# Six input buffers and three output buffers for the expert tiles of layer 1, and its constant fills on ScalarE

**Profiler page.** The page is one execution under the profiler, slowest core; times in us unless marked ns, Lnnn a source line. Parts: engine busy times, 40 slices in busy tenths (PEclk is TensorE's granted clock), DMA queues, the critical chain, the costliest instruction groups (busy, mean ns, idle before and its releaser), DMA issues. The chain is left out here.

```text
span 1546.6 us, 20608 instructions
## 1 busy us (share of the span) xinstructions
PE 1233.1 (80%) x6794; PEld 790.3 (51%) x6795; DVE 753.1 (49%) x1377; ACT 523.5 (34%) x1080; POOL 405.8 (26%) x443
## 2 busy tenths in 40 slices
PE   5799872999999999436989889978867777776587
PEld 2333331999999999422434344446433333333244
DVE  5567531665555664436766767436322222222236
ACT  1275530544343453002654547523111111111110
POOL 3224453332223330231211210011332333333310
PEclk9997665999999999866999999988977777777789
DMA  3412002133222330332353311026411111111124
GB/s 93 164 41 66 26 25 91 65 117 117 86 89 76 97 100 18 106 121 71 111 137 86 98 58 55 15 85 236 177 39 36 38 41 41 42 39 38 33 85 136
DMA packets 82557, 123.43 MB, mean 80 GB/s; under 512 B 17618, under 2 KB 54953, under 8 KB 82226
## 3 DMA queue, kind: packets, MB, share of 16 engines
q1 hardware_dynamic: 72018, 94.92, 19.0%
q0 software_dynamic: 10464, 27.52, 5.6%
HBM read 89.06 MB, written 35.39 MB: 80 GB/s over the span
## 5 line engine op out<-in xcount | busy, mean ns | idle before, releaser
L2047 PE MATMUL pg<-W,hold 128*128 x248 | 169.7, 822 | 14.2 <-ACT hold L2129 9.0
L1771 DVE TENSOR_REDUCE M<-S 128x2 f32<-128x1024 f32 x128 | 153.9, 1220 | 40.6 <-PE S L1390 36.5
L1675 ACT ACTIVATE PT<-S 128x512 f32<-128x512 f32 x256 | 138.8, 594 | 83.7 <-PE S L1414 81.7
L2254 DVE TENSOR_TENSOR hold<-pg,B 128x512 f32<-128x512 f32 x62 | 42.9, 692 | 231.2 <-PE pg L2047 231.2
L1970 POOL DMA_INDIRECT yk<-YS,target x62 | 62.8, 1013 | 252.8 <-DVE YS L2268 240.3
L1198 DVE TENSOR_TENSOR HTm0l<-HFm,HTm0h 128x320 fp32r<-128x320 f32 x128 | 121.9, 952 | 1.0
L222 POOL TENSOR_TENSOR w12l<-stage,w12h 128x1024 fp32r<-128x1024 f32 x28 | 67.9, 2423 | 199.6 <-ACT w12h L216 199.4
L2038 PE MATMUL pg<-ident,XS 128*128 128x128 f32 x124 | 30.6, 336 | 101.8 <-DMA XS<-xf,source 101.3
L1204 DVE TENSOR_TENSOR HFm<-Um,SGm 128x320 f32<-128x320 f32 x128 | 62.4, 487 | 79.5 <-ACT SGm L1167 79.2
L2148 ACT ACTIVATE hold<-hold 128x256 f32<-128x256 f32 x62 | 25.8, 417 | 208.4 <-DVE hold L2254 208.4
L1167 ACT ACTIVATE SGm<-Gm 128x320 f32<-128x320 f32 x128 | 55.9, 437 | 117.9 <-PE Um L1125 117.0
(11 more groups left out here) (275 smaller groups left out, 2630.9 us busy)
## 6 DMA issues: line engine op xcount, KB each, us to landing
stage<-in_W12T SPq DMA_DIRECT2D x32, 512.0 KB, 5.6
stage<-in_W3T SPq DMA_DIRECT2D x16, 512.0 KB, 3.8
W<-in_fc1T SPq DMA_DIRECT2D x2, 3840.0 KB, 24.7
KS<-scrk SPq DMA_DIRECT2D x96, 64.0 KB, 2.2
QS<-scrq SPq DMA_DIRECT2D x96, 64.0 KB, 2.2
W<-yk SPq DMA_DIRECT2D x16, 384.0 KB, 7.9
xs<-zeros POOLq DMA_DIRECT2D x10, 512.0 KB, 4.6
XSm<-xs SPq DMA_DIRECT2D x8, 640.0 KB, 4.9
```

The costliest lines, as they stand in the source:

```text
L1675: act.activation(PT[:, at % SLICES, 2 * hp + j, :], S2[:, j, :], ACT.Exp, scale=HP ** -0.5).then_inc(exp_done, 1)
L1771: dve.tensor_reduce(M[:, n % 3, at:at + 2 * TPB + 1:2 * TPB], out[:, :, :], AX.X, ALU.max).then_inc(S1.done(("max", c)), 1)
L2047: m = pe.matmul(H[:, c % 2, :], XST[:, c % 2, k, :], W1[:, k, bass.ds(e, 1), :], start=(k == 0), stop=(k == KD - 1))
```

**Starting point.**

- median of 3 runs: 1553.24 us (1551.42 to 1553.47)
- the profiled execution: 1548.32 us, span 1546.6 us
- TensorE matmul, busy: 1233.1 us (80%)
- VectorE, busy: 753.1 us (49%)
- ScalarE, busy: 523.5 us (34%)
- GpSimd, busy: 405.8 us (26%)
- mean granted clock of TensorE: 0.864 of full speed

**Task.**

```python
def _L1_ffn_ref(x, gate_w, fc1_w, fc1_b, geglu_mult, fc2_w, fc2_b, s_fc1_w, ...):
    E, TOPK = (15, 3)
    F, FS = 256, 512
    xt = x.reshape(-1, d)                       # 2048 tokens of 256
    scores = softmax(xt @ gate_w.T)
    topk_w, topk_idx = jax.lax.top_k(scores, TOPK)
    topk_w = topk_w / (jnp.sum(topk_w, axis=-1, keepdims=True) + 1e-20)
    comb = jnp.zeros((T, E)).at[jnp.arange(T)[:, None], topk_idx].add(topk_w)
    h = jnp.einsum('td,efd->etf', xt, fc1_w) + fc1_b[:, None, :]
    xh, g = (h[..., :F], h[..., F:])
    a = jax.nn.gelu(g, approximate=False) * xh * geglu_mult[:, None, :]
    yexp = jnp.einsum('etf,edf->etd', a, fc2_w) + fc2_b[:, None, :]
    y = jnp.einsum('etd,te->td', yexp, comb)
    hs = xt @ s_fc1_w.T + s_fc1_b
    xs, gs = (hs[..., :FS], hs[..., FS:])
    ys = (gelu(gs) * xs * s_geglu_mult) @ s_fc2_w.T + s_fc2_b
    return (y + ys).reshape(s, b, d)

# x: 4 x 512 x 256
x = x + _L0_xattn_ref(_layernorm(x), ctx, ctx, ...)     # 8 heads of 4
x = x + _L0_ffn_ref(_layernorm(x), ...)                 # 8 experts, top 2, capacity 640
x = x + _L1_xattn_ref(_layernorm(x), ctx, ...)          # 16 heads of 16
x = x + _L1_ffn_ref(_layernorm(x), ...)
return x
```

**Patch.** In `ffn1`, XS gets six buffers instead of four and YS three instead of four; the loop's body holds six tiles instead of four, and the first six tiles stand ahead of it. In `layer1`, VectorE no longer fills all of VA, KS and QS: it fills only the columns of VA that the values don't overwrite, in two instructions, and ScalarE fills the rows of KS and QS, slot 0 first and slots 1 to 3 in three later beats; the loads of a slot wait for that slot's fills. One wait of VectorE on `biased` is added after the tiles.

```diff
--- before.py
+++ after.py
@@ -1545,7 +1545,7 @@
                 sp.wait_ge(stored[i % PARTS1], 16 * (i // PARTS1 + 1))
                 wait(sp, s2_ready, 2 * BEATS1 * (n - SLOTS1 + 1))
                 if n < SLOTS1:
-                    sp.wait_ge(kones, 1)
+                    sp.wait_ge(kones, 4 * (n + 1))
                 dst, done = ((QS, q_loaded) if w == "q" else (KS, k_loaded))
                 for j in range(2):
                     for i, part in enumerate(TERMS1[w]):
@@ -1692,6 +1692,15 @@
 
             side = {"unit": keep_unit, "xnt": keep_xnt, "ont": keep_ont, "xft": keep_xft}
 
+            def fill_slot(n):
+
+                for buf, value in ((KS, 1.0), (QS, 0.0)):
+                    for r in (32, 96):
+                        act.activation(buf[r:r + 32, n, :, :], env.ones[r:r + 32, 0:1].unsqueeze(2).to_broadcast([32, 2, SEQ]),
+                                       ACT.Copy, scale=value).then_inc(kones, 1)
+
+            fill_slot(0)
+
             for t in range(T0, T_END):
                 s = t - LA
                 if t % BEATS1 == 1 and 1 <= t // BEATS1 <= NG1:
@@ -1700,6 +1709,8 @@
                     keep_out((s - 11) // BEATS1)
                 if 0 <= s < NC1:
                     exps(s)
+                if t in (-7, -6, -5):
+                    fill_slot(t + 8)
                 for name, b in tasks(t):
                     if name in side:
                         side[name](b)
@@ -1707,11 +1718,8 @@
         @block.vector
         def _(dve):
             link = Link(dve, chain)
-            dve.memset(VA[:, :, :, :, :], 1.0).then_inc(va_ones, 1)
-            dve.memset(KS[32:64, :, :, :].bitcast(F32), 1.0)
-            dve.memset(KS[96:128, :, :, :].bitcast(F32), 1.0)
-            dve.memset(QS[32:64, :, :, :].bitcast(F32), 0.0)
-            dve.memset(QS[96:128, :, :, :].bitcast(F32), 0.0).then_inc(kones, 1)
+            for i in range(2):
+                dve.memset(VA[:, i, :, :, HP:VW], 1.0).then_inc(va_ones, 1)
             stats_at = []
 
             def stats(b, i):
@@ -1752,8 +1760,8 @@
 
             def keep_v(b):
 
-                if b == 0:
-                    dve.wait_ge(va_ones, 1)
+                if b < 2:
+                    dve.wait_ge(va_ones, b + 1)
                 out = S1.full(dve, ("v", b))
                 if b >= 2:
                     dve.wait_ge(pv_done, TPB * GPB * (b - 1))
@@ -1865,8 +1873,8 @@
         GE, AT = share("GE1", [P, 2, SEQ]), share("AT1", [P, JS, SEQ])
         HB, GX, A = turns("HB1", [P, 2, 2 * FF1]), turns("GX1", [P, 2, FF1]), turns("A1", [P, 2, FF1])
         AX1, XST = turns("AX1", [P, 2, KF, P]), turns("XST1", [P, 2, KD, P])
-        DEEP = 4
-        XS, YS = sb("XS1", [P, DEEP, D]), sb("YS1", [P, DEEP, D])
+        DEEP, KEEP = 6, 3
+        XS, YS = sb("XS1", [P, DEEP, D]), sb("YS1", [P, KEEP, D])
         YK = W1[:, :, :, :].rearrange("p k e f -> p (k e f)")[:, 0:NT * K1 * D].rearrange("p (t k d) -> p t k d", t=NT, k=K1)
         pg, pw, ta = ps("pg1", [P, 4, SEQ]), ps("pw1", [P, 2, SEQ]), ps("ta1", [P, 2, SEQ])
         H, TP, Y, TA = pg[:, 0:2, :], pg[:, 2:4, :], pw, ta
@@ -1886,9 +1894,9 @@
         yk_loaded = [sem(f"yk_loaded{t}") for t in range(NT)]
         fetched, y_sent = env.fetched, env.y_sent
         block = ctx.enter_context(nc.Block())
-        HEAD = 4
+        HEAD = DEEP
         LOOPS = (TILES1 - HEAD) // DEEP
-        LAST_YS = {c: 16 * ((TILES1 - c + DEEP - 1) // DEEP) for c in range(DEEP)}
+        LAST_YS = {c: 16 * ((TILES1 - c + KEEP - 1) // KEEP) for c in range(KEEP)}
 
         def steps(eng, step):
 
@@ -1930,7 +1938,7 @@
             sp.dma_start(B2[:, :, :], ins["fc2_b"].partition_broadcast(P)).then_inc(b2_loaded, 16)
 
             sp.wait_ge(h_ready, TILES1)
-            for c in range(DEEP):
+            for c in range(KEEP):
                 sp.wait_ge(y_sent[c], LAST_YS[c])
             for t in range(NT):
                 sp.dma_start(YK[:, t, :, :], env.yk.rearrange("(k t p) d -> t p k d", k=K1, p=P)[t]).then_inc(yk_loaded[t], 16)
@@ -1969,8 +1977,8 @@
                 pool.wait_ge(y_done, j + 1)
                 pool.indirect_dma_start(
                     out=env.yk[:, :], out_offset=bass.IndirectOffsetOnAxis(ap=env.moves.target[:, j:j + 1], axis=0),
-                    in_=YS[:, j % DEEP, :], in_offset=None, bounds_check=K1 * TOK - 1, oob_is_err=False,
-                ).then_inc(y_sent[j % DEEP], 16)
+                    in_=YS[:, j % KEEP, :], in_offset=None, bounds_check=K1 * TOK - 1, oob_is_err=False,
+                ).then_inc(y_sent[j % KEEP], 16)
 
             pool.wait_ge(env.xf_stored, 16 * BATCH)
             pool.wait_ge(decoded, 1)
@@ -2263,9 +2271,9 @@
                 j = r * DEEP + c
                 e = dve.value_load(env.expert[0:1, bass.ds(j, 1)], min_val=0, max_val=E1 - 1)
                 dve.wait_ge(y_ready, j + 1)
-                if not (isinstance(r, int) and j < DEEP):
-                    dve.wait_ge(y_sent[c % DEEP], 16 * (r + c // DEEP))
-                dve.tensor_tensor(YS[:, c % DEEP, :], Y[:, c % 2, 0:D], B2[:, bass.ds(e, 1), :].squeeze(1), ALU.add).then_inc(y_done, 1)
+                if not (isinstance(r, int) and j < KEEP):
+                    dve.wait_ge(y_sent[c % KEEP], 16 * (r * (DEEP // KEEP) + c // KEEP))
+                dve.tensor_tensor(YS[:, c % KEEP, :], Y[:, c % 2, 0:D], B2[:, bass.ds(e, 1), :].squeeze(1), ALU.add).then_inc(y_done, 1)
 
             def step(r, c):
                 j = r * DEEP + c
@@ -2282,6 +2290,7 @@
             dve.wait_ge(y_ready, TILES1)
             for c in range(FRONT):
                 dve.wait_ge(shared_done, TPB * (c + 1))
+            dve.wait_ge(biased, BATCH)
             for s in final:
                 if s[0] == "in":
                     shared_gate(s[1], s[2])
@@ -2325,7 +2334,7 @@
         env.wt1, env.moves = sb("wt1", [P, K1, NT]), Moves(sb)
         env.eps = sb("eps", [P, 1])
         env.xf_stored, env.shared_loaded = sem("xf_stored"), sem("shared_loaded")
-        env.fetched, env.y_sent = ([sem(f"{n}{i}") for i in range(4)] for n in ("fetched", "y_sent"))
+        env.fetched, env.y_sent = ([sem(f"{n}{i}") for i in range(m)] for n, m in (("fetched", 6), ("y_sent", 3)))
         env.filled_rows = sem("filled_rows")
         env.scattered_rows = [sem(f"scattered_rows{b}") for b in range(BATCH)]
         env.gathered = [sem(f"gathered{i}") for i in range(GDEEP)]
```

**Predicted.** The prediction took a loop of waits, neither an engine nor the memory, to bound the expert tiles. From 1553 us it took 156 for the tiles and 11 for the start of layer 1: 1386 us, range 1366 to 1425.

**After the run.** The kernel now needs 12.5% less time.

| | before | after |
|---|---|---|
| median of 8 runs | 1552.81 us (1550.66 to 1554.41) | 1359.2 us (1353.35 to 1362.53) |
| ratio, 95% interval | | 0.8748 (0.873 to 0.8766) |
| span of the profiled execution | 1546.6 us | 1350.5 us |
| first turn of a tile to the first product of the shared expert behind the tiles | 1105.23 to 1494.17: 388.9 us | 1093.03 to 1298.13: 205.1 us |
| from there to the end of the span | 52.4 us | 52.4 us |

The change is faster by 193.6 us. In the two traces the spans differ by 196.1 us: the tiles take 183.8 us less, they start 12.2 us earlier, and what follows them is as long as before.

A forecast was written before the change was run, and what follows sets the result against it.

The forecast's parts named there:

- the loop of waits: Expert tiles before the change: neither an engine nor the memory limits, but a loop of waits, 6.26 us a tile.
- Three steps of TensorE: Expert tiles: three steps of 3.2 us between a tile's output and the dependent turn, 9.6 us, cover 4.27 us and handing over.
- The clock was said to stay up: Expert tiles: with the wait gone, the falls of TensorE's clock go too; granted clock before was 0.78.
- Three output buffers: Expert tiles: three output buffers are enough, since a scatter has three steps to land.
- the start of layer 1: Start of layer 1: VectorE's fills held back the split of the first keys by 11.6 us; about 11 us go.
- The step that failed: Expert tiles: 3.65 us a tile and 6 us to fill the pipe, 232 us instead of 388, 156 less.
- TensorE's work: Expert tiles: TensorE's work at full clock is 270.67 x 0.78 / 62 = 3.4 us a tile.
- A quarter of a microsecond more: Expert tiles: estimate of 3.65 us a tile over TensorE's 3.4, with GpSimd and VectorE, including their waits, near 3.1.
- The 6 us for filling: Expert tiles: 6 us to fill the pipe, added to 3.65 us a tile.
- The counter case: Expert tiles: clock stays at half rate, a step takes 6.4 us, tiles and filling 403 us, time 1557 us.

**Why the forecast was right in its causes and wrong in one size.**

**The main cause.** In the kernel before, GpSimd's program fetched the rows of tile j+5 only behind the send of tile j, which waits for that tile's output. From that output to the landed rows 4.9 us pass (0.8 us to the send, 1.0 for the send, 0.3 to the fetch, 2.8 from its issue to the landing), and TensorE had less than 2 us of other work until then. One such output in the trace of the kernel before is this line:

```profile
1331.02 0.42 DVE L2268 TENSOR_TENSOR YS<-pw,B 128x256 f32<-128x256 f32 x1 [0.52 <-issue]
```

It ended at 1331.44 us, TensorE ran out of work at 1333.21, and the rows fetched behind its send were turned at 1336.52, when they had landed. Over all tiles, TensorE's turns waited 101.3 us in 29 waits for rows, and the granted clock was 0.78 over the tiles. The change puts the fetch two tiles earlier in that order. The turns' waits for rows fell to 0.8 us, TensorE's clock rose to 1.00, and the tiles went from 388.9 to 205.1 us. That it is the order was shown from both sides: with six input and three output buffers and the longer loop body, but rows fetched four ahead, the kernel took 1540.6 us; with four and four buffers and the short body, but rows fetched six ahead, it took 1363.8 us, against 1359.2 of the change and 1551 to 1553 of the kernel before.

**What was forecast rightly.** The limit was named as the loop of waits, not an engine. Three steps of TensorE of 3.2 us were said to cover the way from output to rows; they do, though less than 9.6 us of them count, as the output comes in the middle of a step (1181.48 us in the kernel after, with the turn that hangs on it at 1189.16, 7.7 us later). Two almost do: with rows fetched five tiles ahead instead of six, the kernel took 1382.7 us, and ten turns waited 0.4 us each. The clock was said to stay up once the waits were gone, and it did. Three output buffers were called enough: in the loop of the changed kernel VectorE's additions into them show no wait for a send. For the start of layer 1 the forecast was 11 us: VectorE takes the first split of keys 0.1 us after ScalarE instead of 11.6 us, the stretch from the first fill to the first product of the scores went from 56.0 to 43.8 us, and with the new fills alone, on four and four buffers, the kernel was 10.3 us faster (ratio 0.9918, 0.9891 to 0.9945).

**The step that failed** is the length of a tile once the wait is gone. It was put at 3.65 us, with 6 us on top to fill the pipe, 232 us in all; measured were 205.1 us, 3.31 us a tile with the filling included. Those 27 us are the whole distance from the forecast of 1386 us to 1359.2 us, which lies below the range. Two parts of the term made it too large, and the third was right:

- TensorE's work was taken as busy time times mean clock, 270.67 x 0.78 / 62 = 3.4 us. Measured are 199.0 / 62 = 3.21 us, the 3.2 us that one undisturbed step in the trace before had already shown. The busy time fell to 0.74 of what it was, and not to 0.78: the mean clock of the stretch did not scale it. The direct reading of one step was the better of the two. This makes 12 us of the 27.
- A quarter of a microsecond more, from 3.4 to 3.65, had no row behind it, only the remark that GpSimd and VectorE come near 3.1 us a tile with their own waits. For GpSimd that was close: a send and a fetch without any wait take 3.0 us in the kernel after. But this chain runs beside TensorE, and as it is a little shorter than TensorE's step it adds nothing: TensorE was idle for 6.1 us of the 205.1. This makes the other 15 us.
- The 6 us for filling were the right size: TensorE's idle time of 6.1 us lies for the most part at the first and the last tiles, and 62 steps of 3.2 us and 6 us are 204 us.

The lower end of the range left 212 us for the tiles, with the same 11 us at the start, still more than they took.

**The counter case** of the forecast, a clock that stays at half rate all through the tiles and takes the whole gain away (1557 us), did not come: the granted clock was 1.00. The trace before held both sides of it: turns of 0.69 us behind a wait of 3.32 us, and of 0.38 us behind a tile without one.

**How much of the gain was clock.** TensorE's idle time fell by 112 us and its busy time by 72, but that does not say that the clock was worth 72. With the old order, and 9 matmuls without use ahead of every second tile that kept TensorE busy through the wait, the granted clock was 1.00 and the tiles took 346.4 us in one run: 42.5 us less than before. That is a lower bound, as these matmuls stood in the way themselves; the exact share is open.

The Trainium skill, in the page "Perfetto Trace Analysis", section "DMA Instruction — SWDGE (GPSIMD)", says that the profiled end of a DMA instruction on GpSimd is the end of descriptor generation and not the end of the movement. The traces agree that it is not the end of the movement: a fetch keeps GpSimd busy for 0.98 us by the median, and its rows land 2.8 us after the issue.

**What to carry to other kernels.**

Where one queue both sends results and fetches inputs in order, the lead of a fetch is set by the send ahead of it, and in this kernel not by the number of buffers: count the consumer's steps between the output that the send waits for and the use of the fetched rows, and compare them with the way from that output to the landing. Moving the fetch in the program may be all that it takes, and it costs no memory; here that worked because a buffer is free again once its tile has been turned, long before that tile's output is sent. When the wait is gone, size the step by the work of the busiest engine in one undisturbed step of the trace, and add nothing for engines whose chains are shorter. Check how much shorter they are: here GpSimd's 3.0 us stand beside a step of 3.15 us, so with GpSimd's work as it is, a faster step of TensorE could gain little more than 0.1 us a tile.

**What the hardware showed that was not expected.**

Short waits did not lower TensorE's granted clock: with rows fetched five ahead its turns waited 10 times for rows, 0.7 us at the longest and 4.0 us in all, TensorE was idle for 24.1 us of the 227.5, and the clock over the tiles was 1.00; in the kernel before the turns waited 29 times, 101.3 us in all, at a clock of 0.78. And matmuls without use kept the clock at 1.00 through a wait: with 9 of them ahead of every second tile a kernel with more work took 1506.9 us instead of 1556.4 us, in one run of each.
